# Time mixing: shifted sums made one unit at a time, a block ahead, from a copy in SBUF

### What is the reference?

```python
xx = jnp.pad(x, ((0, 0), (1, 0), (0, 0)))[:, :-1]
xk = x * time_mix_k + xx * (1.0 - time_mix_k)
xv = x * time_mix_v + xx * (1.0 - time_mix_v)
xr = x * time_mix_r + xx * (1.0 - time_mix_r)
k = jnp.einsum('btc,dc->btd', xk, Wk)
v = jnp.einsum('btc,dc->btd', xv, Wv)
sr = jax.nn.sigmoid(jnp.einsum('btc,dc->btd', xr, Wr))
w = -jnp.exp(time_decay)
rwkv = sr * _wkv(w, time_first, k, v)      # a decaying scan over t
return jnp.einsum('btd,cd->btc', rwkv, Wo)
```

### What does the change do?

- The transposed chunk is copied from PSUM to SBUF (XT, with one column ahead for the last token of the block before), and the lerps read that copy: one operation for 512 columns, where there were one for a single column, one for 511, and a copy of the carried column.
- XK has two buffers. The transposes, scalings and lerps of chunk j = u + 9 are done between the units u, on all three engines; nine chunks are done ahead of the first unit.
- On ScalarE the exponential of the keys of unit u + 1 stands ahead of `inverse(u - 1)`.
- MX has four buffers instead of six, AB one instead of two.
- The rows to transpose go through eight tiles of their own (X2R), and the residual rows are loaded a second time, into ROWS, near the end of the stage. `z_add` waits for them.
- The weights of chunks 0 and 1 are loaded during the feed-forward ahead, those of chunks 2 to 7 once the first four row tiles have landed.

```diff
@@ -149,6 +150,11 @@
             self.ROWS = sb("ROWS", [128, NT * ROW], F32, a)[:].rearrange("p (t d) -> p t d", d=ROW)
         with ExitStack() as a:
             self.W2A = sb("W2A", [128, FC * D], BF16, a)[:]
+        self.R = Mem()
+        with ExitStack() as a:
+            self.R.XK = [sb(f"XK{i}", [128, 3 * NC * 512], BF16, a)[:].rearrange("p (i c t) -> p i c t", i=3, c=NC)
+                         for i in range(2)]
+            self.R.XT = sb("XT", [128, NC * 513], F32, a)[:].rearrange("p (c t) -> p c t", c=NC)
         sb("REGION_A", [128, NT * ROW])
         with ExitStack() as a:
             self.W1A = [sb(f"W1A{i}", [128, 4096], BF16, a)[:] for i in range(4)]
@@ -160,9 +166,8 @@
             m.JS = sb("JS", [128, D], BF16, a)[:]
             m.ST = [sb(f"slst{i}", [128, 12], F32, a)[:] for i in range(2)]
         with ExitStack() as a:
-            m = self.R = Mem()
-            m.XK = sb("XK", [128, 3 * NC * 512], BF16, a)[:].rearrange("p (i c t) -> p i c t", i=3, c=NC)
-            m.MX = [sb(f"MX{i}", [128, 512], F32, a)[:] for i in range(4)]
+            m = self.R
+            m.X2R = [sb(f"X2R{i}", [128, D], F32, a)[:] for i in range(8)]
         self.XBA = sb("XB", [128, NC * T], BF16)
         self.XB = [self.XBA[:, c * T:(c + 1) * T] for c in range(NC)]
 
@@ -243,11 +248,10 @@
         with ExitStack() as a:
             m = self.R
             m.EE = [sb(f"EE{i}", [128, 1024], F32, a)[:].rearrange("p (i t) -> p i t", i=2) for i in range(3)]
-            m.AB = [sb(f"AB{i}", [128, 2 * 513], F32, a)[:].rearrange("p (i t) -> p i t", i=2) for i in range(2)]
+            m.AB = sb("AB", [128, 2 * 513], F32, a)[:].rearrange("p (i t) -> p i t", i=2)
             m.ER = [sb(f"ER{i}", [128, 512], F32, a)[:] for i in range(2)]
-            m.MX += [sb(f"MX{i}", [128, 512], F32, a)[:] for i in (4, 5)]
+            m.MX = [sb(f"MX{i}", [128, 512], F32, a)[:] for i in range(NMX)]
             m.CAB = sb("CAB", [128, 2 * NC], F32, a)[:].rearrange("p (c i) -> p c i", i=2)
-            m.CAR = sb("CAR", [128, 2 * NC], F32, a)[:].rearrange("p (b c) -> p b c", b=2)
             m.OMK = sb("OMK", [128, 3 * NC], F32, a)[:]
             m.DEC = sb("DEC", [128, NC], F32, a)[:]
             m.DCOL = sb("DCOL", [128, NC], F32, a)[:]
@@ -257,7 +261,7 @@
                 m.KVR[c] = sb(f"KVR{c}", [128, 3 * 1024], BF16, a)[:]
             with ExitStack() as b:
                 m.OT = [sb(f"OT{i}", [128, NC * 512], BF16, b)[:] for i in range(2)]
-            for c in (0, 1, 2, 3):
+            for c in (2, 3, 0, 1):
                 m.KVR[c] = sb(f"KVR{c}", [128, 3 * 1024], BF16, a)[:]
             m.RWK = sb("RWK", [128, NC * T], BF16, a)[:]
 
@@ -676,6 +680,8 @@
                 e.memset(k.ROWS[:, :, D + 1:ROW], 0.0)
             if n == 0:
                 e.wait_ge(s.x_bias, biased_before(t))
+            else:
+                e.wait_ge(s[f"res{residual_group(t)}_in"], 16 * RESIDUAL_TILES[residual_group(t)])
             e.scalar_tensor_tensor(k.ROWS[:, t, 0:D], k.PAIR[t % 3], 1.0, k.ROWS[:, t, 0:D], ALU.mult, ALU.add,
                                    accum_out=m.SUM[:, t:t + 1]).then_inc(s.z_add, 1)
         t = it - 1
@@ -832,6 +838,10 @@
         load_w2(2 + i)
     load_w2(6)
     load_w2(7)
+    if n == 0:
+        e.wait_ge(s.up_mm, FC)
+        load_kvr(e, k, 0)
+        load_kvr(e, k, 1)
     e.wait_ge(s.slot_id, 4 * n + 4)
     for i in range(NS):
         e.wait_ge(s.sl_out, NS * n + i + 1)
@@ -1024,21 +1034,42 @@
 
 
 def mix_sync(e, k):
-    s = k.s
+    s, m = k.s, k.R
     e.wait_ge(s.back0, 16 * NS // 2)
     e.wait_ge(s.back1, 16 * NS // 2)
     rows = k.X2.rearrange("(t p) d -> t p d", p=128)
     for t in range(NT):
-        e.dma_start(out=k.ROWS[:, t, 0:D], in_=rows[t]).then_inc(s[f"xr{t // 4}_in"], 16)
+        if t >= 8 and t % 4 == 0:
+            e.wait_ge(s.tt_mm, NC * (t // 4 - 1))
+        e.dma_start(out=m.X2R[t % 8], in_=rows[t]).then_inc(s[f"xr{t // 4}_in"], 16)
+    for t in range(NT):
+        if t == 0:
+            e.wait_ge(s.pr_mm, 3 * 3 * NC)
+        if t == 5:
+            e.wait_ge(s.pr_mm, 3 * NU)
+            e.wait_ge(s.lerp, 3 * NU)
+            e.wait_ge(s.mx_done, 3 * NU)
+        e.dma_start(out=k.ROWS[:, t, 0:D], in_=rows[t]).then_inc(s[f"res{residual_group(t)}_in"], 16)
+
+
+def residual_group(t):
+    return 0 if t < 5 else t // 4
+
+
+RESIDUAL_TILES = (5, 3, 4, 4)
+
+
+def load_kvr(e, k, c):
+    for i, w in enumerate((k.ktd, k.vtd, k.rtd)):
+        e.dma_start(out=k.R.KVR[c][:, i * 1024:(i + 1) * 1024],
+                    in_=w[:, c * 1024:(c + 1) * 1024]).then_inc(k.s[f"kvr{c}_in"], 16)
 
 
 def mix_gpsimd(e, k):
     s, m = k.s, k.R
-    e.wait_ge(s.dn_mm, NS)
-    for c in range(NC):
-        for i, w in enumerate((k.ktd, k.vtd, k.rtd)):
-            e.dma_start(out=m.KVR[c][:, i * 1024:(i + 1) * 1024],
-                        in_=w[:, c * 1024:(c + 1) * 1024]).then_inc(s[f"kvr{c}_in"], 16)
+    e.wait_ge(s.xr0_in, 16 + 64)
+    for c in range(2, NC):
+        load_kvr(e, k, c)
     ot = k.otd.rearrange("p (c g m) -> p c g m", g=2, m=512)
 
     def gated(u0, u1):
@@ -1050,45 +1081,55 @@
             at = c * T + blk * 512
             e.tensor_tensor(m.RWK[:, at:at + 512], ee[:, 0, :], ee[:, 1, :], ALU.mult).then_inc(s.rwk, 1)
 
-    gated(0, NU - 8)
-    e.wait_ge(s.pr_mm, 3 * (NU - 6))
+    gated(0, NU - 6)
+    e.wait_ge(s.pr_mm, 3 * (NU - 4))
     e.dma_start(out=m.OT[0].rearrange("p (c m) -> p c m", m=512), in_=ot[:, :, 0]).then_inc(s.wo0_in, 16)
-    gated(NU - 8, NU - 6)
-    e.wait_ge(s.pr_mm, 3 * (NU - 4))
+    gated(NU - 6, NU - 5)
+    e.wait_ge(s.pr_mm, 3 * (NU - 3))
     e.dma_start(out=m.OT[1].rearrange("p (c m) -> p c m", m=512), in_=ot[:, :, 1]).then_inc(s.wo1_in, 16)
-    gated(NU - 6, NU)
+    gated(NU - 5, NU)
     e.wait_ge(s.pr_mm, 3 * NU)
     for g in range(4):
         e.dma_start(out=k.W1A[g], in_=k.w1d[1][g]).then_inc(s[f"w1_{g}_in"], 16)
+
+
+AHEAD = NC + 1
 
 
 def mix_tensor(e, k):
     s, m, P = k.s, k.R, k.P
     e.wait_ge(s.sl_z, NS)
     free = (s.ek, s.ekv, s.er)
-    for blk in range(NTT):
-        e.wait_ge(s[f"xr{blk}_in"], 16 + 64)
-        for c in range(NC):
-            i = blk * NC + c
-            if i >= 2:
-                e.wait_ge(s.lerp, 3 * (i - 1))
-            for j in range(4):
-                mm = e.transpose(P[4 + i % 2][:, 128 * j:128 * j + 128],
-                                 k.ROWS[:, 4 * blk + j, c * 128:(c + 1) * 128], k.IDF[:])
-            mm.then_inc(s.tt_mm, 1)
-        for c in range(NC):
-            u = blk * NC + c
-            if blk == 0:
-                e.wait_ge(s[f"kvr{c}_in"], 48)
-            for i in range(3):
-                if u >= 2:
-                    e.wait_ge(free[i], u - 1)
-                for kc in range(NC):
-                    if c == 0:
-                        e.wait_ge(s.lerp, 3 * (blk * NC + kc) + i + 1)
-                    mm = e.matmul(P[(0, 2, 6)[i] + u % 2], m.KVR[c][:, i * 1024 + kc * 128:i * 1024 + kc * 128 + 128],
-                                  m.XK[:, i, kc, :], start=(kc == 0), stop=(kc == NC - 1))
-                mm.then_inc(s.pr_mm, 1)
+
+    def turn(j):
+
+        blk, c = j // NC, j % NC
+        if c == 0:
+            e.wait_ge(s[f"xr{blk}_in"], 16 + 64)
+        if j >= 2:
+            e.wait_ge(s.xt_ev, j - 1)
+        for i in range(4):
+            mm = e.transpose(P[4 + j % 2][:, 128 * i:128 * i + 128],
+                             m.X2R[(4 * blk + i) % 8][:, c * 128:(c + 1) * 128], k.IDF[:])
+        mm.then_inc(s.tt_mm, 1)
+
+    for j in range(AHEAD + 1):
+        turn(j)
+    for u in range(NU):
+        blk, c = u // NC, u % NC
+        if blk == 0:
+            e.wait_ge(s[f"kvr{c}_in"], 48)
+        for i in range(3):
+            if u >= 2:
+                e.wait_ge(free[i], u - 1)
+            for kc in range(NC):
+                if c == 0:
+                    e.wait_ge(s.lerp, 3 * (blk * NC + kc) + i + 1)
+                mm = e.matmul(P[(0, 2, 6)[i] + u % 2], m.KVR[c][:, i * 1024 + kc * 128:i * 1024 + kc * 128 + 128],
+                              m.XK[blk % 2][:, i, kc, :], start=(kc == 0), stop=(kc == NC - 1))
+            mm.then_inc(s.pr_mm, 1)
+        if u + AHEAD + 1 < NU:
+            turn(u + AHEAD + 1)
 
 
 def mix_scalar(e, k):
@@ -1099,17 +1140,23 @@
     e.wait_ge(s.dec_a, 1)
     e.activation(m.DCOL, m.DEC, AF.Exp, scale=-1.0).then_inc(s.dec_a, 1)
 
-    def scaled(blk):
-
-        for c in range(NC):
-            j = blk * NC + c
-            e.wait_ge(s.tt_mm, j + 1)
-            for i in range(3):
-                q = 3 * j + i
-                if q >= 6:
-                    e.wait_ge(s.lerp, q - 5)
-                e.activation(m.MX[q % 6], P[4 + j % 2], AF.Identity,
-                             scale=k.CP[:, 72 + 8 * i + c:73 + 8 * i + c]).then_inc(s.mx_done, 1)
+    def scaled(j):
+
+        c = j % NC
+        xt = m.XT[:, c, :]
+        if j >= NC:
+            e.wait_ge(s.lerp, 3 * (j - NC) + 3)
```

(75 more changed lines are left out.)

### Where does the old version spend its time?

One profiled execution on the slowest core, in us unless ns is written; L12 is line 12 of the kernel. 1 busy time (PEld: TensorE's weight loads), 2 busy tenths in 40 slices (PEclk: granted clock), 3 DMA queues, 4 the chain that ended last, 5 costly groups with the idle time before them and its releaser, 6 DMA issues.

```text
span 1631.1 us, 19385 instructions; the slowest of 8 cores (1611.9 to 1631.1 us)
## 1 busy us (share of the span) xinstructions
PE 1248.0 (77%) x5937; PEld 518.9 (32%) x5937; DVE 691.1 (42%) x1524; ACT 774.5 (47%) x1201; POOL 175.4 (11%) x182
## 2 busy tenths in 40 slices
PE   3999888878888672899997193939385472899996
PEld 1433222222222231444443141414142131444443
DVE  0433333353333596200221367777776696100121
ACT  4357788858888583233122234343332582233122
POOL 1000300040000101200011201111112001200110
PEclk9999899989998896899998596968688795999998
DMA  9303000120008455993111950000030954992110
GB/s 150 53 14 91 1 13 14 49 69 13 1 16 140 151 204 168 220 154 53 52 53 39 231 130 1 1 1 1 0 46 15 230 206 164 216 160 44 52 52 39
DMA packets 39555, 134.85 MB, mean 83 GB/s; under 512 B 3873, under 2 KB 10657, under 8 KB 34848
## 3 DMA queue, kind: packets, MB, share of 16 engines
q0 software_dynamic: 24096, 79.83, 25.2%
q1 hardware_dynamic: 15360, 53.79, 9.2%
HBM read 146.06 MB, written 42.07 MB: 115 GB/s over the span
## 4 chain that ended last, share of the span: by engine, by line
PE 56%; DVE 15%; issue 12%; ACT 9%; DMA 6%; POOL 1%; ACTq 0%; DVEq 0%; SPq 0%; POOLq 0%
PE SL L919 10%; PE SL L906 8%; PE CX L370 8%; PE P L330 6%; PE SL L352 5%; PE CX L906 4%; PE P L336 3%; PE CX L919 3%; DVE EE L1185 2%; DVE AB L1182 2%; DVE AB L1180 2%; DMA WV<-Wvh 2%; PE SL L594 2%; DVE XK L1163 2%; DMA WR<-wr_row 1%
## 5 line engine op out<-in xcount | busy, mean ns | idle before, releaser
L429 ACT ACTIVATE PBt<-SL 128x1024 bf16<-128x1024 f32 x200 | 169.4, 891 | 47.4 <-PE SL L352 45.4
L330 PE MATMUL P<-XB,WQK 128*128 128x512 bf16 x512 | 158.3, 398 | 22.0 <-DMA XB<-xT 22.0
L426 ACT ACTIVATE PBt<-SL,BSP 128x512 bf16<-128x512 f32 (+1 forms) x240 | 131.1, 625 | 89.4 <-PE SL L352 88.8
L919 PE MATMUL SL<-W2A,Hs 128*128 128x512 bf16 x768 | 166.7, 379 | 2.9 <-ACT Hs L1005 2.9
L352 PE MATMUL SL<-QK 64*128 64x512 bf16 (+3 forms) x640 | 118.9, 367 | 44.8 <-ACT PBt L429 26.7
L906 PE MATMUL SL<-XST,W1A 128*128 128x512 bf16 x640 | 141.4, 379 | 0.0
L1089 PE MATMUL SL<-XK,KVR 128*128 128x512 bf16 x512 | 126.5, 402 | 12.8 <-ACT EE L1128 12.2
L1076 PE MATMUL CX<-IDF,ROWS 128*128 128x128 f32 x128 | 31.2, 398 | 129.4 <-DVE XK L1163 96.4
L919 PEld LDWEIGHTS SL<-W2A,Hs 128*128 128x128 bf16 x768 | 75.0, 98 | 94.0 <-issue 3.9
L370 PE MATMUL CX<-PBt,VTHI 128*128 128x512 bf16 (+3 forms) x320 | 90.8, 368 | 11.9 <-DVE PBt L489 6.9
L1010 ACT ACTIVATE JS<-XP 128x1024 bf16<-128x1024 f32 x16 | 16.9, 1057 | 169.9 <-DVE XP L981 169.9
(11 more groups left out here) (173 smaller groups left out, 1883.0 us busy)
## 6 DMA issues: line engine op xcount, KB each, us to landing
X<-ROWS SPq DMA_DIRECT2D x32, 516.0 KB, 2.7
W1A<-W1g POOLq DMA_DIRECT2D x16, 1024.0 KB, 10.8
W2A<-W2g POOLq DMA_DIRECT2D x16, 1024.0 KB, 15.7
X<-TWICE SPq DMA_DIRECT2D x16, 512.0 KB, 2.7
ROWS<-X SPq DMA_DIRECT2D x16, 512.0 KB, 29.9
y<-TWICE SPq DMA_DIRECT2D x16, 512.0 KB, 3.0
XB<-xT POOLq DMA_DIRECT2D x4, 1024.0 KB, 37.8
ROWS<-xrows SPq DMA_DIRECT2D x2, 2048.0 KB, 13.8
```

The source lines that it names most:

```text
L330: mm = e.matmul(out, k.WQK[:, w0:w0 + 128], k.XB[c][:, tt * 512:tt * 512 + 512], start=(c == 0), stop=(c == NC - 1))
L426: ac = e.activation(pb[:, i * 512 + lo:(i + 1) * 512], sl[:, i * 512 + lo:(i + 1) * 512], AF.Exp, scale=0.125, bias=k.BSP[:, b:b + 1])
L429: ac = e.activation(pb.rearrange("p (a b) -> p a b", a=2)[:, :, lo:512], sl.rearrange("p (a b) -> p a b", a=2)[:, :, lo:512], AF.Exp, scal ...
L919: mm = e.matmul(k.PAIR[i % 3][:, half * 512:half * 512 + 512], m.H[:, f * NSEL + i * 128:f * NSEL + i * 128 + 128], k.W2A[:, f * D + half ...
```

### What were the times without the change?

| what | before |
|---|---|
| time, median of 3 | 1633.33 us (1631.51 to 1673.3) |
| profiled execution: its time, its span on the slowest core | 1632.85 us, 1631.1 us |
| spans of the 8 cores | 1611.9 to 1631.1 us |
| granted TensorE clock, mean of a core | 0.890 to 0.900 of full speed |
| TensorE, VectorE, ScalarE, GpSimd busy | 77%, 42%, 47%, 11% |

### Faster or slower?

Run time went down by 5.3%.

| what | before | after |
|---|---|---|
| time, median | 1632.68 us | 1546.54 us (1544.11 to 1547.26) |
| ratio of after to before, 95% interval | | 0.9472 (0.9453 to 0.9491) |
| profiled execution, span of its slowest core | 1631.1 us | 1545.4 us |
| granted TensorE clock, mean of a core | 0.890 to 0.900 | 0.919 to 0.928 |

The change is 86 us faster, inside the predicted range and near its lower end.

A forecast was written before the change was run, and what follows sets the result against it. VectorE was taken to pace the units: rows near 908, first lerps done about 935, 23 units at 7.9 us and 8 at 5.9, output projection 73 us or more earlier. Forecast 1560 us, between 1545 and 1588.

The forecast's parts named there:

- the residual rows, loaded a second time: Near the stage's end: their loads were predicted to be issued in time for their tiles; no size given.
- both reasons: Between units: exponential placed ahead and next block's lerps filling VectorE together remove TensorE's lerp phases and VectorE's wait, 55.2 us in all.
- Rows ahead of weights: At the stage's start: rows without the weight traffic beside them land about 11 us earlier, near 908.
- A unit: VectorE's work per unit: about 5.5 us plus 2.1 to 2.2 of lerps, with gaps 7.9 us; 5.9 without lerps.
- the single-column lerps: In the lerps: these operations go, 20.6 us of records, partly overlapped.
- 27 us to the end of the first chunks' lerps: After the first rows near 908: nine lerp triples, fed by four ScalarE operations each, end at about 935.
- the allowance of about 11 us: At the stage's end: last product put at about 1165 to 1175, output projection starting 73 us or more earlier than 1248.
- the phase of transposes and lerps before the change: In each of four blocks before the units: about 23 us in which TensorE only transposes.
- The forecast way to end slower: In the units: TensorE, gapped every unit, stays at the lower clock, giving about 1690 us; slower overall given 0.03.

### Why was the prediction right?

**The main cause.** VectorE sets the pace of the time mixing, and the change removed its idle time, by the lerps that now lie between the units and by the exponential that now comes ahead of the work that waits for VectorE: from the first transpose to the output projection it was idle for 91.8 us before and is idle for 17.3 after, while its busy time stayed at 237 us. That is 74.5 us. The other 13.5 are the first rows, which land 19.46 us after TensorE's last feed-forward matmul instead of 32.92. The prediction named both, and named VectorE and not TensorE as the bound of the units. The time, 1546.54 us for the 1560 forecast, is in its range. It also said that the residual rows, loaded a second time, come in time for their tiles, and VectorE's list of waits behind the stage has none for them.

**Which part of the change does it.** Two parts cure the same wait: ScalarE's new order, with the next unit's exponential ahead of the logarithm and exponential that wait for VectorE, and the lerps between the units. The old order with the lerps in phases of their own took 1632 us; the new ScalarE order alone 1592.6; everything but that order 1556.1; everything 1546.5. (The last two also have the rows ahead of the weights; the lerps between the units were not run without that.) The gains, 39 and 76 us, don't add up to the 86: once the next block's lerps (2.07 us) lie between chain and product, the exponential of the old order hides behind them, and the order matters only in the last units, which have no lerps left. And the order alone freed 64.7 us of VectorE's idle time but lost 25.4 of it to longer scans, 2.10 us for 1.26, beside GpSimd; with lerps between the units less is lost so. The prediction gave both reasons at once and didn't divide them; the sum came out all the same since it priced the unit as a whole, at VectorE's work.

**Rows ahead of weights.** It was put at about 11 us and was 13.5. With the weights of chunks 2 to 7 beside the rows again, and all else as in the change, the wait was 33.24 us and the kernel took 1560.4 us, 13.9 more. Behind the rows stands an engine without slack, so each microsecond of their wait is one of the time.

**A unit.** 7.9 us was forecast with lerps and 5.9 without. VectorE's products start 7.76 us apart (997.02 to 1004.78), and 6.26 apart in the last units (1117.81 to 1124.07). Neither figure counted GpSimd, and both were added up from whole records and gaps, while the records overlap a little (997.02 + 0.68 = 997.70, and the next starts at 997.62) and the gaps did not come. In the run in which GpSimd wrote a constant and read nothing, products start 7.29 us apart with lerps (992.55 to 999.84) and 5.30 without (1105.20 to 1110.50). So the first figure was right by cancelling: 0.6 us too much for the work, against 0.47 us that come from GpSimd. The second was 0.36 us too low: again 0.6 us too much for the work, against 0.96 us from GpSimd.

**What was missed: the shorter work was given back.** The prediction counted the single-column lerps as gone, which they are: 20.6 us of records, partly overlapped. Yet VectorE's busy time didn't fall on balance. Before, GpSimd's product of a unit (at 1041.07 us, for 1.28) began in VectorE's wait, which ended at 1041.58, and ran on beside VectorE's product, which has one operand in PSUM and kept its 0.69 us. Now VectorE has no wait, and in 30 of the 32 units one of its records is longer: the second scan takes 2.22 us for 1.25 in 8 units, and a two-column copy 0.64 us for 0.16 in 22 of those with lerps. With GpSimd writing a constant instead of reading two operands, both went back to 1.26 and 0.16 us, and VectorE's busy time fell by 17.3 us. VectorE's timeline of a unit without lerps in the changed kernel, then GpSimd's at the same unit:

```profile
1112.21 1.28 DVE L1232 TENSOR_TENSOR_SCAN AB<-DCOL,CAB,EE 128x512 f32<-128x512 f32 x1
1113.40 2.23 DVE L1234 TENSOR_TENSOR_SCAN AB<-DCOL,CAB,EE 128x512 f32<-128x512 f32 x1
```

```profile
1113.21 1.34 POOL L1082 TENSOR_TENSOR RWK<-EE 128x512 bf16<-128x512 f32 x1 [6.24 <-ACT EE L1167]
```

GpSimd starts within the first scan and ends at 1114.55; the second scan, which needs 1.25 us, ends at 1115.63, about 1.1 us behind GpSimd's end. That is about as long as one scan takes in the row of scans (1112.21 to 1113.40), so by these times it waited and didn't run slower. The Trainium skill, in "SBUF — State Buffer", section "Who interferes with whom", says that a VectorE instruction with two SBUF inputs contends with a GpSimd instruction that reads SBUF, not with one that only writes. For the scan this trace and the run with the constant agree: 2.22 us beside the product, 1.26 beside the constant, which ran into the scan by 0.31 us. The copy has one input, so that sentence does not explain its wait. It ends with GpSimd's product (997.62 + 0.64 = 998.26 against 996.70 + 1.53 = 998.23 us):

```profile
996.70 1.53 POOL L1082 TENSOR_TENSOR RWK<-EE 128x512 bf16<-128x512 f32 x1 [6.24 <-ACT EE L1167]
```

```profile
997.02 0.68 DVE L1222 TENSOR_TENSOR EE<-EE,SL 128x512 f32<-128x512 f32 x1
997.62 0.64 DVE L1231 COPY AB<-CAB 128x2 f32<-128x2 f32 x1
```

**The mis-sized terms.** The prediction added up the first rows at 908 us, 27 us to the end of the first chunks' lerps, 23 units of 7.9 us and 8 of 5.9. That is 1164 us for VectorE's last product. It wrote 1165 to 1175, which is 73 to 83 us of gain, and its forecast took the 73; the stage gained 87.5. So most of the 14 us between forecast and result is the allowance of about 11 us on top of the sum. In the sum itself, 2.5 us are the earlier rows; VectorE's first product came 25.9 us after the first transpose, for 27; and from first to last product it was 226.4 us (1155.39 - 928.95) for 229. Against that, the output projection starts 2.6 us behind the last product (1157.97), which the sum left out. Each term was a little generous, none was wrong in kind. One reading was off without bearing on the sum: the phase of transposes and lerps before the change was put at about 23 us for TensorE, and in blocks two to four TensorE had no other work for 34.6 to 36.6 us (987.88 to 1022.43 in the second).

**The forecast way to end slower** was that TensorE, with a gap in every unit, falls to the lower clock and stays there. It did not come. TensorE has a gap of about 2 us in many units, and some runs of sixteen matmuls still take 5.30 us instead of 3.62 (at 1021.79 and 1076.17). But the granted clock of the stretch rose from 0.78 to 0.90 of full speed. Before, the clock was low in the lerp phases, where TensorE did little, and high in the units (from, to, us, busy us of PE, PEld, DVE, ACT, POOL, granted clock, DMA share, GB/s):

```profile
1080.00:1110.00 30.00, 10.01 (x33) 5.66 (x34) 23.77 (x60) 15.83 (x26) 1.82 (x2) 0.50 0.00 1
1110.00:1160.00 50.00, 43.09 (x193) 19.10 (x191) 36.54 (x52) 14.72 (x26) 7.63 (x6) 0.94 0.00 0
```

The 0.50 is the lower of the clock's two levels (1.2 of 2.4 GHz). These phases are gone.

### What carries over to other kernels?

When a stage is paced by an engine that waits in every turn, price the turn as that engine's work alone and look for anything independent to put into the wait; two cures for one wait don't add up. An engine without idle time left begins to pay for neighbours that used to run in its pauses, so look again at the length of its records after the change, not only at its gaps. And before more is taken from a stage, read what the next one waits for: in the run in which GpSimd wrote a constant, 18 us taken from VectorE's stage turned into 19 us more of waiting for one load of 512 KB, while the DMA engines were full.

### What did the runs show of the hardware?

- A GpSimd product of 1.27 us with two SBUF operands can hold a VectorE scan for 0.97 us (2.22 for 1.25), and even a copy of two columns for 0.48 us (0.64 for 0.16). A GpSimd memset of 0.53 us that ran into the scan by 0.31 us did not hold it; no memset met the copy.
- The same GpSimd product took 1.53 us where it began within a lerp (at 996.70 us, with the third lerp ending about 997.0), and 1.27 us in the kernel before. That VectorE held it is read from these times; no run changed it.
- With 18 weight loads beside them the first 2 MB of rows came 13.8 us later.
